# Scores of a bank in one product, and TensorE without fillers after the opening, in a four-layer transformer kernel

**Profiler page.** One profiled execution on the slowest core, in us unless ns is written; L12 is line 12 of the kernel. 1 busy time (PEld: TensorE's weight loads), 2 busy tenths in 40 slices (PEclk: granted clock), 3 DMA queues, 4 the chain that ended last, 5 costly groups with the idle time before them and its releaser, 6 DMA issues.

```text
span 132.6 us, 3292 instructions; the slowest of 8 cores (131.7 to 132.6 us)
## 1 busy us (share of the span) xinstructions
PE 124.5 (94%) x1329; PEld 103.1 (78%) x1329; DVE 63.6 (48%) x216; ACT 48.3 (36%) x119; POOL 20.5 (15%) x49
## 2 busy tenths in 40 slices
PE   6969999999999999999999999999999969899992
PEld 1545876989995877999999588899998636583991
DVE  1635455655453735664344553542214745544752
ACT  0432632221250362311325109286548216320540
POOL 7543001200001001200020100140000423123200
PEclk9999999999999999999999999999999999999999
DMA  4994089999995049999999999400000000000000
GB/s 128 166 291 151 4 235 252 302 312 288 336 363 215 5 82 281 263 298 331 310 308 343 353 318 327 180 0 0 0 0 5 0 0 0 5 0 0 0 0 20
DMA packets 7237, 21.47 MB, mean 162 GB/s; under 512 B 940, under 2 KB 2100, under 8 KB 7224
## 3 DMA queue, kind: packets, MB, share of 16 engines
q1 hardware_dynamic: 6784, 20.75, 50.8%
q10 hardware_dynamic: 440, 0.52, 1.5%
HBM read 21.21 MB, written 0.07 MB: 160 GB/s over the span
## 4 chain that ended last, share of the span: by engine, by line
PE 81%; DVE 8%; DMA 5%; issue 2%; ACT 1%; POOL 0%; ACTq 0%; DVEq 0%
PE scores L708 38%; PE key_bank L708 13%; PE max_bank L708 9%; PE query_bank L708 9%; DMA const_att<-const_att_in 5%; PE turn_bank L708 3%; PE key_bank L764 2%; PE query_bank L764 1%; PE turn_bank L764 1%; PE max_bank L764 1%; DVE x L631 1%; DVE hiddens L598 1%; DVE sum_recip L536 1%; PE turn_bank L929 1%; PE turn_bank L980 0%
## 5 line engine op out<-in xcount | busy, mean ns | idle before, releaser
L708 PE MATMUL scores<-fT,experts 128*128 128x128 f32 x320 | 41.2, 277 | 0.3 <-DVE hiddens L598 0.3
L708 PEld LDWEIGHTS scores<-fT,experts 128*128 128x128 f32 x320 | 38.2, 192 | 0.6 <-DVE hiddens L598 0.4
L400 ACT ACTIVATE gates<-scores 128x384 f32<-128x384 f32 (+1 forms) x16 | 8.7, 545 | 27.0 <-PE scores L708 27.0
L598 DVE TENSOR_TENSOR hiddens<-gates,scores 128x256 f32<-128x256 f32 (+1 forms) x32 | 11.0, 384 | 13.9 <-ACT gates L400 13.0
L283 POOL TENSOR_TENSOR rstd<-moments,minus_half 128x1 f32<-128x1 f32 x10 | 5.5, 552 | 73.3 <-DVE moments L481 73.3
L708 PE MATMUL query_bank<-experts,hiddens 128*128 128x128 f32 x86 | 11.7, 275 | 0.0
L533 DVE TENSOR_REDUCE neg_max<-scores 128x4 f32<-128x512 f32 (+1 forms) x16 | 8.9, 616 | 4.8 <-PE scores L708 4.8
L708 PE MATMUL max_bank<-experts,hiddens 128*128 128x128 f32 x78 | 10.8, 277 | 0.0
L408 ACT ACTIVATE hiddens<-scores,columns 128x128 f32<-128x128 f32 x32 | 9.0, 372 | 4.7 <-PE scores L708 4.7
L708 PEld LDWEIGHTS query_bank<-experts,hiddens 128*128 128x128 f32 x86 | 10.7, 192 | 0.0
L708 PEld LDWEIGHTS max_bank<-experts,hiddens 128*128 128x128 f32 x78 | 9.7, 192 | 0.0
(11 more groups left out here) (260 smaller groups left out, 209.6 us busy)
## 6 DMA issues: line engine op xcount, KB each, us to landing
experts<-exp_in SPq DMA_DIRECT2D x8, 768.0 KB, 14.0
experts<-exp_in SPq DMA_DIRECT2D x8, 576.0 KB, 10.0
experts<-exp_in SPq DMA_DIRECT2D x8, 512.0 KB, 17.7
experts<-exp_in SPq DMA_DIRECT2D x8, 256.0 KB, 13.9
rows<-rows_in SPq DMA_DIRECT2D x1, 640.0 KB, 15.9
att<-att_in SPq DMA_DIRECT2D x1, 516.0 KB, 14.1
experts<-dense_in SPq DMA_DIRECT2D x1, 512.0 KB, 15.0
att<-att_in SPq DMA_DIRECT2D x1, 264.0 KB, 14.8
```

Source lines behind the costliest of these rows:

```text
L400: act.activation(gate[e % 2][:, 0:n], score_bank[e % 2][:, 0:n], FUNCTION[l]).then_inc(sem("activated"), 1)
L598: dve.tensor_tensor(hidden[e % 2][:, part], gate[e % 2][:, part], score_bank[2 + i][:, 0:128 * chunks], ALU.mult).then_inc(sem(f"hidden{l} ...
L708: return pe.matmul(out, left, right, start=start, stop=stop, skip_group_check=True)
```

**Timings so far.**

| what | value |
|---|---|
| median of 3 runs | 135.29 us (135.09 to 152.63) |
| profiled execution, its own time | 134.82 us |
| its span on the slowest core | 132.6 us (131.7 to 132.6 over the cores) |
| granted clock | 1.00 on seven cores, 0.998 on one |
| TensorE busy (products) | 124.5 us, 94% |
| TensorE busy (weight loads, which overlap) | 103.1 us, 78% |
| VectorE, ScalarE, GpSimd busy | 63.6, 48.3, 20.5 us |
| chain that ended last: TensorE, VectorE, DMA | 81%, 8%, 5% |

**Task.**

```python
for l in range(4):                     # x, ctx: 128 x 128 on each core
    h = layernorm(x)
    if l < 3:                          # 16 heads of 8
        x = x + softmax(mask(q(h) @ k(ctx).T)) @ v(ctx) @ w_o + b_o
    else:                              # a decoder layer of its own, 8 heads of 16
        t = ln1(h + self_attention(h))             # each token sees only itself
        t = ln2(t + cross_attention(t, ctx))
        x = x + ln3(t + relu(t @ lin1.T) @ lin2.T)
    x = x + sum(weight[e] * expert[e](layernorm(x)) for e in range(8))   # top 1 or 2 of 8
```

**Modification.** Two things are done. The scores of a bank, which were one product for each head, become one product over all the heads of the bank: the stationary tile is the same for them, and the key rows stand side by side. The fillers behind the opening go, all 29 of them; those of the opening stay. The turned scores stay as they were.

```diff
-WARM_START, WARM_COPY, WARM_OUT, WARM_TURN, WARM_SELF, WARM_FINAL = [2, 1, 0], 2, [2, 0, 0, 2], [0, 0, 0, 1], 1, 8
-WARM_VALUE = [1, 1, 0, 2]
-WARM_QUERY = 1
+WARM_START = [2, 1, 0]
...
             def scores(l):
                 pe.wait_ge(sem("key_rows"), l + 1)
                 pe.wait_ge(sem("qT"), l + 1)
-                for i in range(slots(l)):
-                    for j in range(4):
-                        last = mm(score_bank[j][:, 128 * i:128 * i + 128], qT[group(j)],
-                                  key_rows[group(j), 128 * i:128 * i + 128], start=(l == 3 and i == 0), stop=True)
+                for j in range(4):
+                    last = mm(used(l, score_bank[j]), qT[group(j)], key_rows[group(j), 0:128 * slots(l)],
+                              start=(l == 3), stop=True)
                 last.then_inc(sem("scores"), 1)
...
-                        keep_warm(k_bank, WARM_QUERY)
...
-                keep_warm(q_bank, WARM_OUT[l])
...
                 pe.transpose(t_bank[:, 0:128], x, ident)
-                if l == 3:
-                    keep_warm(q_bank, 1)
...
-                else:
-                    keep_warm(q_bank, 1)
...
-                else:
-                    keep_warm(q_bank, WARM_VALUE[l])
...
-                    keep_warm(t_bank, WARM_TURN[l])
...
-                    keep_warm(m_bank, WARM_TURN[l])
...
-            keep_warm(score_bank[3], WARM_COPY)
...
-            keep_warm(score_bank[1], WARM_SELF)
             pe.wait_ge(sem("mid_sum"), 1)
             pe.transpose(t_bank[:, 0:128], mid_sum, ident).then_inc(sem("midT_ps"), 1)
-            keep_warm(k_bank, WARM_COPY)
             attention(3)
...
-            keep_warm(k_bank, 2 * WARM_COPY)
             pe.wait_ge(sem("dense_gain"), 1)
...
             last.then_inc(sem("dense_down"), 1)
-            keep_warm(k_bank, WARM_FINAL)
             feed_forward(3)
```

**Estimate beforehand.** The prediction took TensorE's products on the path and its clock to decide: 0.2 us from scores and 0.3 us from fillers gave 134.8 us, and one short clock fall of about 1.4 us made it 136.2 us, range 134.4 to 138.8 us.

**Outcome.** The kernel now needs 4.4% more time.

The changed kernel takes 141.51 us (141.06 to 142.01, 4 runs) against 135.41 us before: a ratio of 1.0438, with a 95% interval of 1.0392 to 1.0484. It is 6.1 us slower, and outside the range of 134.4 to 138.8 us. Runs of 147 to 155 us, in which some cores of one die had a clock of 0.81 to 0.87, came up with the kernel before and with every kernel of the experiments, and are left out of all ratios and of the run times given for the experiments.

What follows compares the result with a forecast made beforehand.

Steps and rivals of the forecast that it cites:

- Merged scores, 0.2 us less: Scores in each of four layers: one merged product saves three in four weight loads, 0 to 0.1 us a layer.
- Fillers lie in waits: The 29 dropped fillers, 25 in the last layer: 6.2 us of TensorE busy time, nearly all in waits.
- the 0.3 us: Ahead of the last layer's dense block: xT ready at 116.30 us, products begin at 116.60 us, so 0.3 us comes back.
- Whether the clock falls, and how often: Last layer without its 25 fillers: even chances that TensorE's clock falls; one short fall likeliest.
- What the clock costs: Products run at the lowered clock: 1 to 3 us of doubled products if the clock falls.
- the likeliest case: One short fall of TensorE's clock, costing about 1.4 us of doubled products: 136.2 us.
- The path to the other side: Falls to 1.2 GHz just ahead of the last experts and in the self-attention: strongest way to a slowdown, 138.8 us.
- the sum at an unchanged clock: Whole kernel, clock held: merged scores and the gain ahead of the dense block give 0.5 us less, 134.8 us.

**Why the prediction was wrong.**

The main cause: without its 25 fillers of the last layer TensorE's granted clock falls from 1.00 to 0.50, which is 2.4 to 1.2 GHz, on every core, at least twice, and the products that are then on the chain take double time. With the scores merged and the four early fillers dropped, but these 25 kept, the clock stayed at 1.00 and the time was 0.9956 (0.9919 to 0.9993) of that before; with all fillers dropped it was 1.0438.

**Merged scores, 0.2 us less: right in kind, too large.** The prediction had the four row groups still running side by side and only weight loads saved. The scores went from 1.17 to 1.14 us in each of the first three layers, and on every core the last layer begins 0.10 us sooner after the first scores (91.28 against 91.38 us on the slowest). The Trainium skill, "TensorE: Matmul & The Clock Gate", section "Why this matters for your kernels", says that products of 32 rows in distinct row groups run concurrently; the trace agrees, with eight records of about 0.6 us each within 1.14 us.

**Fillers lie in waits: right, but for the size of the 0.3 us.** The prediction had nearly all of their 6.2 us off the path and 0.3 us on it, ahead of the dense block. With 16 of them dropped, a core that kept its clock at 1.00 gained 0.15 us there (1.57 to 1.42 us), half of what was expected: 0.14 us still pass between the end of the vector engine's xT (115.98 us) and the first product on it (116.12 us), which the prediction counted as gained. The core gave 0.08 us back behind it (3.86 to 3.94 us), in the dense block's first products (0.89 to 0.97 us, start to start). Without the other nine, the scores of the last layer come no sooner (6.42 us after the transpose of x into that layer on cores whose clock had only just fallen, 6.43 us before). At full clock the fillers cost next to nothing, and dropping them brings next to nothing.

**Whether the clock falls, and how often: the step that failed first.** The prediction gave a fall even chances, as no row of the kernel before shows a stretch without fillers, and took one short fall as the likeliest. It fell in every profile without all 25, on at least seven of the eight cores, and with none of the 25 at least twice on each. The prediction looked at one long stretch, with 13.0 us of needed products in 20.4 us. The falls came in three places in it or right behind it: in the self-attention, at the end of the cross-attention, and in the norms behind the dense block. That TensorE is thinner there than on the whole is not what the records show: ahead of two falls on the slowest core it was busy 3.17 of 5.00 us and 1.78 of 2.80 us, the same share as 13.0 of 20.4. So the falls could not be read off the busy share, and which rule they follow stays open. The Trainium skill, "TensorE: Matmul & The Clock Gate", section "What's actually happening", holds that the throttled state is the default and that activity releases it; the trace agrees in that the clock of the slowest core came back to 1.00 only at about 131 us, after the experts' products had run without a gap since 126.93 us.

**What the clock costs: the term that was mis-sized.** The prediction took 1 to 3 us of doubled products, 1.4 us for one short fall in the likeliest case. Measured on the slowest core: 1.87 us for the first fall (through the cross-attention), 2.0 us in the dense block and to the transpose behind it, and 2.3 us from there to the fourth expert's up products, 6.22 us in all. The dense block's first products, which took 0.89 us at 1.00 in the kernel before (start to start), took 1.84 us at 0.50. The falls were long: at least 6 us and 13.5 us on that core. One fall alone did cost what the prediction had for it: 1.9 us on a core with the first only, 1.6 to 2.8 us on the cores with the last only. What the likeliest case left out is that every core falls more than once, and that a fall can run on. Dropping only the 16 fillers behind the cross-attention cost a ratio of 1.0167 (1.0115 to 1.022), only the nine ahead 1.016 (1.0099 to 1.0221), and both more than the two together. The traces offer a reason: with the later 16 in place a fall at 117 us was over by 121 us, and without any it ran on into the experts, to about 131 us, on three cores, the slowest ones.

**The path to the other side was the right one, at too low a price.** A fall ahead of the last experts together with one in the self-attention was named as the strongest way to a slowdown, at 138.8 us, that is 4.0 us above the sum at an unchanged clock. That is near to what happened, at 141.5 us: on the slowest core the second fall began earlier, at about 117 us, ahead of the dense block. The prediction does not name that block, which lost 2.0 us together with the norm behind it.

**What to carry to other kernels.**

A filler in a wait can cost next to nothing (16 of them 0.07 us here) and shows no benefit in any row as long as it works. Before dropping it, look at what lies behind the stretch, since products behind it pay the half clock; the busy share that was left did not tell here whether the clock would hold. Drop the fillers of one stretch at a time and read the granted clock of all cores, for the slowest one sets the time. When many small products share a stationary tile and already run side by side in the row groups, joining them saves weight loads, which here were nearly hidden, and hardly any time (0.03 us a layer).

**What the runs showed that was not expected.**

The clock fell although TensorE was never idle for long: on the slowest core after, the gaps between the last layer's start and the first fall at about 107 us were of 0.25 to 0.69 us, and on another core the records show it busy in 2.20 of the 3.20 us ahead of its fall at about 105 us. Part of that time were the products of one column for the dense bias (0.95 us of records).

The same code fell on some cores and not on others: with 16 fillers dropped, from the dense block on, core 4 went through a stretch with 1.49 of 4.00 us busy at 1.00 throughout, and the seven others fell between about 121 and 124 us.

```profile
118.20:122.20 4.00, 1.49 (x8) 0.76 (x6) 1.97 (x7) 0.28 (x1) 1.10 (x2) 1.00 0.00 0
```

With all fillers dropped the first fall lasted nearly 7 us on seven cores and about 3.4 us on one, even though products ran nearly without a gap for the last 5 us of it on the slowest core. What sets when a core falls was not tried.

In the last layer no core traced showed a granted clock between the two levels, save in a stretch of 1 us in which it changed. In the kernel before, all eight cores had TensorE busy 94 or 95% of the time, and kept 1.00 (one 0.998).
